# Four stacked graph layers on two interleaved graphs: slope moved into the activation, four rounds transposed on TensorE, separate buffers for the second output layer, new instruction order

**Trace summary.** How to read it: one execution, slowest core, us unless ns; L and a number is a source line. 1 busy time by engine, 2 the same in 40 slices (tenths; PEclk the granted TensorE clock), 3 DMA queues, 4 the chain that set the end, 5 groups by cost and what they waited for, 6 DMA issues and landing times. The chain is left out here.

```text
span 416.1 us, 4857 instructions; the slowest of 8 cores (404.4 to 416.1 us)
## 1 busy us (share of the span) xinstructions
PE 322.9 (78%) x1546; PEld 219.2 (53%) x1546; DVE 257.4 (62%) x627; ACT 197.8 (48%) x445; POOL 33.5 (8%) x35
## 2 busy tenths in 40 slices
PE   1799892895465566784968988999978999996970
PEld 1799750342122334362754745757845575684850
DVE  0280529866784975979298388752576839744136
ACT  1564214533343353753446459706485976225440
POOL 0110000000200000200200000002000011110032
PEclk9965997597667868898695999999989999998896
DMA  7992003638288344075412413400134221210001
GB/s 194 290 317 96 2 2 69 161 75 180 48 186 194 84 111 109 19 169 117 102 35 67 101 30 74 100 3 0 38 69 97 53 48 40 63 52 0 0 0 50
DMA packets 34328, 35.85 MB, mean 86 GB/s; under 512 B 4352, under 2 KB 32256, under 8 KB 33920
## 3 DMA queue, kind: packets, MB, share of 16 engines
q1 hardware_dynamic: 34304, 35.55, 34.7%
HBM read 9.32 MB, written 1.05 MB: 25 GB/s over the span
## 5 line engine op out<-in xcount | busy, mean ns | idle before, releaser
L749 PE MATMUL b_ring<-ptb,whb 128*128 128x512 f32 x128 | 61.0, 633 | 2.9 <-DMA ptb<-Sb 2.4
L954 ACT ACTIVATE Zg<-Zg,GQ 128x512 f32<-128x512 f32 x48 | 34.1, 711 | 47.5 <-DVE GQ L1181 47.5
L749 PEld LDWEIGHTS b_ring<-ptb,whb 128*128 128x128 f32 x128 | 25.5, 203 | 33.5 <-issue 33.0
L1193 DVE STREAM_TRANSPOSE Sg<-Zg 128x512 f32<-128x512 f32 x56 | 35.4, 679 | 5.3 <-DMA ptg<-Sg 5.2
L682 PE MATMUL b_ring<-W,xtb 128*128 128x258 f32 x128 | 33.9, 412 | 5.4 <-ACT whb L907 2.8
L1164 DVE SCALAR_TENSOR_TENSOR Zb<-Zb 128x512 f32<-128x512 f32 x32 | 23.2, 747 | 18.8 <-ACT Zb L922 18.8
L1181 DVE CUSTOM_DVE_ANT_1 Zg<-s_ring,mask 128x512 f32<-128x512 f32 x48 | 30.2, 681 | 3.3 <-PE s_ring L765 3.3
L682 PEld LDWEIGHTS b_ring<-W,xtb 128*128 128x128 f32 x128 | 25.4, 205 | 12.1 <-ACT whb L907 3.6
L692 PE MATMUL s_ring<-W,ht 128*128 128x258 f32 x128 | 28.7, 380 | 0.0
L1193 DVE STREAM_TRANSPOSE Sb<-Zb 128x512 f32<-128x512 f32 x40 | 25.3, 683 | 2.9 <-ACT Zb L930 2.8
L692 PEld LDWEIGHTS s_ring<-W,ht 128*128 128x128 f32 x128 | 24.2, 189 | 4.0 <-issue 0.5
(11 more groups left out here) (196 smaller groups left out, 615.6 us busy)
## 6 DMA issues: line engine op xcount, KB each, us to landing
ptg<-Sg SPq DMA_DIRECT2D x96, 128.0 KB, 2.7
ptb<-Sb SPq DMA_DIRECT2D x48, 128.0 KB, 2.7
ptg<-Sb SPq DMA_DIRECT2D x32, 128.0 KB, 2.7
W<-w_dram SPq DMA_DIRECT2D x2, 1024.0 KB, 14.1
ptb<-Sg SPq DMA_DIRECT2D x16, 128.0 KB, 2.6
xb<-x_dram SPq DMA_DIRECT2D x2, 512.0 KB, 7.1
Zb<-adj_dram SPq DMA_DIRECT2D x1, 1024.0 KB, 8.7
ht<-w3t_dram SPq DMA_DIRECT2D x1, 1024.0 KB, 10.3
```

Source lines behind the costliest of these rows:

```text
L749: last = pe.matmul(job.bank[:, :], whb[:, h % 2, j, k * P:(k + 1) * P], back_pt("b", b, h)[:, :, :, j, :].rearrange("p a t r -> p t a r"), ...
L954: act.activation(z, z, ACT.Exp, bias=GQ[:, q % 2, g:g + 1], scale=-1.0, accum_out=zs1[:, t, HG * m + g:HG * m + g + 1]).then_inc(probs["g" ...
L1193: dve.transpose(S[p][:, half, :, tile].rearrange("p c j r -> p c (j r)"), by_c(Z[p][:, t])).then_inc(turned(p, n, t)[0], 1)
```

**Old kernel.**

- time, median of 3 (lowest to highest): 428.27 us (427.96 to 447.55)
- span of the profiled execution, slowest core: 416.1 us
- spans of the 8 cores: 404.4 to 416.1 us
- mean granted clock, the two dies: 0.873 and 0.877
- PE busy: 322.9 us (78%)
- DVE busy: 257.4 us (62%)
- ACT busy: 197.8 us (48%)

**Task.**

```python
def gat(x, W, a, slope):                     # layers 0, 2, 3
    Wh = x @ W
    e = Wh @ a_src + (Wh @ a_dst).T          # 512 x 512 from two vectors
    e = where(e > 0, e, slope * e)           # leaky ReLU, slope 0.2, 0.2, 0.01
    return softmax(where(adj > 0, e, -inf)) @ Wh

x = ln(x + concat(gat(x, W0, a0, 0.2), x @ W0))            # 128 features each
q, k, v = x @ Wq.T + bq, x @ Wk.T + bk, x @ Wv.T + bv      # layer 1: 8 heads of 32
x = ln(x + softmax(where(adj > 0, q @ k.T / sqrt(32), -inf)) @ v @ Wo.T + bo)
x = ln(x + gat(x, W2, a2, 0.2))
h = elu(concat(gat(x, W3[i], a3[i], 0.01) for i in range(4)))   # layer 3: 4 heads of 256
o = elu(gat(h, W4, a4, 0.01))                                   # output layer
x = ln(x + ln(relu(o @ w1 + b1) @ w2 + b2 + o) * gamma + beta)
```

**Patch.**

1. `leaky` uses `ACT.Prelu` with the slope as `alpha` where it used `ACT.Identity`; the slope instruction of `maxima` on DVE (L1164) is gone.
2. `PE_ROUNDS = ((1, 3, 5, 7), ())`: rounds 1, 3, 5, 7 of graph 0 are transposed by PE into `b_ring` and copied to `ptg` by ACT, in a new stream `p`. For them DVE doesn't transpose and no blocks are moved by DMA. They read keys in natural order, which ACT writes a second time beside DVE's reordered keys.
3. Graph 1's output layer, feed-forward and store have buffers of their own: `whf` for `whc`, `xf` for `ob`, `xtg[1]` for `exc`, `xtf` and `xtb` for `hidden` and `xte`.
4. The steps are split into more streams (w: weight products and bias; p; y: value projection, and `qk` of the second half; h: head outputs of layer 1; u: projections; o: head outputs of layer 3), and `TURNS` is new for all engines.
5. The evacuation of `v` goes from DVE to ACT.
6. PE begins with 36 transposes of the identity that nothing reads.

```diff
+PE_ROUNDS = ((1, 3, 5, 7), ())
+def turned_by_pe(part, b, h):
+    return part in PE_TURNED or (part == "g" and h in PE_ROUNDS[b])
...
 HEADS = """
 ...
-b.1.1.g b.1.2.b b.1.3.g c.1.4.t
+b.1.1.g b.1.2.b b.1.3.g c.1.4.b
...
+WARM_UP = 36
...
+        natural_keys = xtb[:, :, :]
+        hidden, xte = (qkt[0][:, 0], xtf[:, :, :]), (qkt[0][:, 1], xtb[:, :, :])
+        outs = ob, xf
...
-            return {"f": whf[:, :, :], "b": whb[:, h % 2], "c": whc}[part], D
+            return {"f": whf[:, :, :], "b": whb[:, h % 2], "c": (whc, whf[:, :, :])[b]}[part], D
...
+            pe.wait_ge(s_id, 2)
+            for _ in range(WARM_UP):
+                pe.transpose(rings["x"][0][0][:, 0:P], ident[:, :], ident[:, :])
...
+            def turn_round(q, b):
+
+                for g in range(HG):
+                    job = jobs["p", b, "ptrans", q, g]
+                    pe.wait_ge(*probs["g"].at(b, HG * q + g + 1))
+                    free(job)
+                    for j in range(T):
+                        last = turn(job, j * P, zbuf("g", b, q)[:, g, j * P:(j + 1) * P])
+                    last.then_inc(job.full, 1)
+                    yield
...
-                    pe.matmul(job.bank[:, :], qkt[b][rows, 0, m, t * P:(t + 1) * P], qkt[b][rows, 1, m, :],
+                    keys = natural_keys[rows, m, :] if turned_by_pe("g", b, q) else qkt[b][rows, 1, m, :]
+                    pe.matmul(job.bank[:, :], qkt[b][rows, 0, m, t * P:(t + 1) * P], keys,
                               start=True, stop=True).then_inc(job.full, 1)
...
-                    act.activation(z[:, t, :], job.bank[:, :], ACT.Identity, bias=whs[:, t, n:n + 1]).then_inc(done, 1)
+                    act.activation(z[:, t, :], job.bank[:, :], ACT.Prelu, bias=whs[:, t, n:n + 1],
+                                   alpha=slope(part)).then_inc(done, 1)
...
+            def rows_of_round(q, b):
+
+                for g in range(HG):
+                    if g == 0 and (q >= T or later(b)):
+                        act.wait_ge(*tile_free(b, q))
+                    job = jobs["p", b, "ptrans", q, g]
+                    yield from evacuate(job, ptg[:, q % T, :, g],
+                                        job.bank[:, :].rearrange("p (j a r) -> p a j r", j=T, a=G4))
...
-                        dve.scalar_tensor_tensor(out=z[:, t, :], in0=z[:, t, :], scalar=a, in1=z[:, t, :],
-                                                 op0=ALU.mult, op1=ALU.max).then_inc(sloped[part].of(b), 1)
...
-                        for g in range(HG):
+                        for g in range(0 if turned_by_pe(part, b, h) else HG):
                             yield from turn_head(h, g, b)
```

More of the change, by code:

```diff
@@ L44, with output_stages, projection_stages, attention_stages @@
 ROUNDS = H1 // HG * T
-BIAS_ROUND = T
 def round_stages():
[L51 to L79, removed]
+    return [("norm", 0), ("xpose", 1), ("qk", 0)] + [("round", q) for q in range(ROUNDS)]
+def output_stages():
+    s = []
+    for m in range(K):
+        s += [("recip", m), ("hattn", m), ("zbc", m), ("hattn_rest", m), ("heads_out", m)]
+    return s + [("xbo", 1), ("oproj", 1), ("norm", 1)]
+def projection_stages():
+    return [("xbeta", 0), ("xpose", 0)] + [("wh", h) for h in range(H3)]
+def attention_stages():
+    return [(stage, h) for h in range(H3) for stage in ("fbc", "exp", "turn")]
+def head_output_stages():
+    return [(stage, h) for h in range(H3) for stage in ("zbc", "attn")]
 STAGES = {"a": [("xpose", 0), ("wh", 0), ("addh", 0), ("fbc", 0), ("exp", 0), ("ptrans", 0), ("attn", 0)],
           "g": round_stages(),
+          "p": [("turned", q) for q in range(ROUNDS)],
+          "y": [("v", 1), ("qk", 1)],
+          "h": output_stages(),
+          "w": [("first", 0), ("rest", 0), ("bias", 0)],
           "f": [("xpose", 2), ("wh", 9), ("fbc", 9), ("exp", 9), ("ptrans", 9), ("attn", 9), ("norm", 2)],
-          "b": back_stages(),
+          "u": projection_stages(),
+          "b": attention_stages(),
+          "o": head_output_stages(),
           "c": [("wh", 4), ("fbc", 4), ("exp", 4), ("ptrans", 4), ("attn", 4)],
@@ L147, in head_order @@
         yield (part, int(b), int(h)), pair
-def stage_list(engine, part):
-    return back_stages_dve() if (engine, part) == ("dve", "b") else STAGES[part]
 def take_turns(engine, steps):
-    parts = {(p, b): steps(p, b, stage_list(engine, p)) for p, b in PARTS}
+    parts = {(p, b): steps(home(p), b, STAGES[p]) for p, b in PARTS}
     for key in turns(engine):
@@ L160, in take_turns, with fillings @@
         assert next(steps_left, parts) is parts
+WARM_UP = 36
 RING_BANKS = {"s": 4, "x": 2, "b": 2}
 def ring_of(part, b, stage):
-    if part == "b" or (part, b) == ("f", 0):
+    if part in "bwp" or (part, b) == ("f", 0):
         return "b"
-    return "s" if (part, stage) == ("g", "zbc") or stage in ("wh", "qk", "scores", "attn") else "x"
+    return "s" if (part, stage) == ("h", "zbc") or stage in ("wh", "qk", "scores", "attn") else "x"
 def pipelined(part, b):
     return (part, b) == ("c", B - 1)
-WEIGHT_STEPS = (K * H3 + H3 * K) // 2
 EARLY_TILES = (1, T)
-def fillings(part, b):
-    for stage, h in STAGES[part]:
+def fillings(stream, b):
+    part = home(stream)
+    for stage, h in STAGES[stream]:
         if stage == "round":
             yield [("scores", h, g) for g in range(HG)]
+        elif stage == "turned":
+            for g in range(HG if turned_by_pe("g", b, h) else 0):
+                yield [("ptrans", h, g)]
         elif stage == "hattn_rest":
             yield []
+        elif stage == "rest":
+            yield [("products", 0, 0)]
+            yield from (2 * K - 1) * [[]]
+            yield [("products", 0, 1)]
+            yield from (2 * K - 1) * [[]]
+        elif stage == "bias":
+            yield [("columns", 0, 0)]
+            yield [("sum", 0, 0)]
         elif (part, stage) == ("c", "wh"):
@@ L309, in graph_layers @@
                .rearrange("p (t n) -> p t n", t=T))
-        exc = xtg[0].rearrange("p k n -> p (k n)")
+        exc = [x.rearrange("p k n -> p (k n)") for x in xtg]
         bv_rows, bv_columns = ex[:, 0:D], ex[:, D:2 * D]
@@ L390, in graph_layers @@
         number_in_s = {key: n for keys in users.values()
-                       for n, key in enumerate(key for key in keys if key[0] not in PE_TURNED)}
+                       for n, key in enumerate(key for key in keys if not turned_by_pe(*key))}
         def zbuf(part, b, h):
@@ L468, in attended, with tile_free @@
         def attended(b):
-            job = jobs["g", b, "hattn", K - 1, 0]
+            job = jobs["h", b, "hattn", K - 1, 0]
             return job.full, job.count
+        def tile_free(b, h):
+            m, t = divmod(h, T)
+            if t < HALF:
+                return half_attended.at(b, m)
+            outputs = jobs["h", b, "hattn", m - 1, 0] if m else jobs["h", b - 1, "hattn", K - 1, 0]
+            return outputs.full, outputs.count
         block = ctx.enter_context(nc.Block())
@@ L508, in steps @@
                 for stage, h in stages:
-                    if (part, stage, b) == ("g", "qk", 0):
+                    if (part, stage, h, b) == ("g", "qk", 0, 0):
                         late_loads()
                         yield
-                    if stage in ("turn", "round"):
+                    if stage in ("turn", "round") and not turned_by_pe(part, b, h):
                         n = turn_number(part, b, h)
@@ L519, in steps @@
                         else:
[L521 to L525, removed]
+                            if h >= T or later(b):
+                                sp.wait_ge(*tile_free(b, h))
                             dst = ptg[:, h % T]
@@ L618, in xpose @@
             def xpose(part, h, b):
-                src = xf if part == "f" else ob if part in "de" else xb[:, b]
+                src = xf if part == "f" else outs[b] if part in "de" else xb[:, b]
                 if part == "a":
                     pe.wait_ge(x_loaded[b], 16)
-                elif part == "b" and not later(b):
-                    pe.wait_ge(s_late_wa, 4)
                 if part in "de":
@@ L671, in wh @@
                         drained(jobs[part, b, "xpose", {"a": 0, "f": 2, "b": 0}[part], k])
-                if part != "b" and not later(b):
-                    pe.wait_ge(*((s_wa0, 2) if part == "a" else (s_late_wa, 4)))
+                if not later(b):
+                    if part == "a":
+                        drained(jobs["w", 0, "first", 0, 0])
+                    elif h in (0, 9):
+                        pe.wait_ge(*products(0))
                 n = projected(part, b, h)[1] + 2
@@ L694, in product @@
                     return last
+                if not later(b):
+                    pe.wait_ge(*products(1))
                 early = K * (H3 - 1)
@@ L771, in hattn @@
                 rounds = range(T * m + HALF * half, T * m + HALF * (half + 1))
-                last = {pair("g", b, q): q for q in rounds}
```

(100 more changed lines are left out.)

246 lines of the change are left out of this document (113 added, 133 removed), and 32 rows, old and new, of the table TURNS.

**Effect.** New time over old: 0.8437, so faster.

| | before | after |
|---|---|---|
| time, median | 428.19 us (427.96 to 447.55, 4 runs) | 361.22 us (360.69 to 361.64, 4 runs) |
| ratio | | 0.8437, 95% interval 0.8398 to 0.8476 |
| span of the profiled execution | 416.1 us | 359.2 us |
| spans of the 8 cores | 404.4 to 416.1 us | 355.9 to 359.2 us |
| PE busy | 322.9 us | 325.1 us |

The cores in the executions of one kernel fall into two groups by granted clock, 12 to 22 us apart; both medians are times of a core with the lower clock, while the profiled execution of the kernel before had no such core, so its span is 57 us above the later one where the medians are 67 apart. So a stage is compared fairly only at the same clock.

The account below looks back on a forecast made before the run. It took PE work alone to bound 336 to 378 us, and fixed-order dependences layer 1's rounds. Gains of 25, 8 and 8 us, 41 less 12 for new transposes, took 29 off 428: 399, taken as 402, range 386 to 421.

Parts of the forecast that it names:

- Layer 1's rounds: Three stretches of layer 1's rounds where PE idles 42 us in all; 60% taken as filled, 25 us.
- the stage after them, where f and b begin, and the tail: After layer 1's rounds and at the end, where graph 0's feed-forward can fill graph 1's waits: another 8 us gained.
- full of PE work: Most of the span from 250 us on; from 336 to 378 us PE busy 41.07 of 42 us.
- Perhaps 8 us from the higher clock that goes with a busier PE: In layer 1's rounds, a higher clock gives back perhaps 8 us of the 84 busy there.
- The 12 us of new transposes: On PE, 64 more transposes cost 12 us, set against the gains; 32 such had held it 6.1 us.
- ScalarE's 16 copies: On ACT, 16 more copies were to take about 11 us.
- VectorE's busy time: DVE loses the slope, about 39 us, and sixteen block transposes, 10.9 us, and comes to about 205 us.
- The counter-argument: Slope and block transposes mostly off the path, new PE and ACT work eats the gain: 424 us, within 2%; chance 0.13.

**Why the prediction was wrong.**

The main cause of the 67 us is the new order of steps with what came with it, 36 us, and then the work taken off VectorE, 30 us. With the slope and graph 0's block transposes both back on VectorE but the new order kept, the kernel took 391.6 us, against 361.2 with them gone and 427.3 before. Of each kernel's cores some are granted a clearly higher mean clock than the others; on those with the higher one the same two steps are 411.5 to 373.6 us and from there to 335 or 337 us, about 38 each. The slope, for its part, counts only because the order is new: with it gone and the old order kept the kernel took 423.6 us. The rounds were not moved alone under the old order. In the profiled executions TensorE's idle time fell from 93 to 34 us.

- **Direction: right.** Faster by more than 2% was forecast with 0.80.
- **Layer 1's rounds: nearly right in their sum, less so in their terms.** The forecast filled 25 us of TensorE's idle time, took 8 more from a higher clock and gave 12 for the new transposes: 21 us. The two rounds stages became 25.8 us shorter (60.0 to 46.5 and 65.0 to 52.7). In them 33 us of idle time were filled and TensorE's busy time grew by 7.6. The stretches of the forecast, 42 to 168 us, are not quite these stages, 62 to 187 us. And only about half of that gain came with the work: with all of it back on VectorE the two stages, on a core at the higher clock, took 111.4 us, against 125.0 before.
- **The step that failed: the 8 us for "the stage after them, where f and b begin, and the tail", and nothing at all for the rest of the span.** Nothing was set down for the start, and no reason given. Up to the first scores the kernel gained 20.5 us, and between the last scores and the first head product 12.6. What TensorE was busy with at the start was, for 14.1 us, one block of 72 two-column weight products, ahead of transposes that ScalarE waited for. Put back in a block in the changed kernel they cost 13.2 us (374.4 against 361.2), and about as much on cores of either clock (371.6 against 357.7, and 349.3 against 335 or 337). That is the largest piece of the new order that a run isolated.
- **The head stage, from the first product of layer 3's heads to the last, was put at nothing too, as "full of PE work", and it was not full.** In the kernel before it took 142.0 us at a clock of 0.97, with 9 us idle. The changed kernel, on a core at 1.00 in an execution without the 36 warm-up transposes, took 124.5 us for it. With all the work back on VectorE and the new order kept it was 138.1 us at 0.99, so most of this gain comes with the work. In the profiled execution of the changed kernel, where cores ran at 0.81 up to 252 us, it took 142.9 us, and the gain can't be seen.
- **"Perhaps 8 us from the higher clock that goes with a busier PE": right in graph 0's rounds, hardly in graph 1's.** In the profiled executions the clock rose from 0.72 to 0.96 there, and from 0.81 to 0.82 in graph 1's rounds. The 0.81 from 168 to 252 us is not a price of the change: with only the slope gone from the old kernel, two cores had 0.81 from 222 to 264 us as well. What the clock alone gave back no run tells.
- **"The 12 us of new transposes": the cost was real but not on the path.** 64 transposes added 10.8 us to their group's busy time, and taking them out (with VectorE doing the work) made the kernel 12.3 us slower, not faster. VectorE was then busy for 42.4 us of graph 0's rounds and TensorE for 40.6, where it had been 35.7 and 46.2. ScalarE's 16 copies took 9.0 us where 11 were reckoned, a figure for which the rows named there show nothing.
- **VectorE's busy time came to 213.7 us,** where 205 was forecast; the forecast's own terms give 207.5.
- **The counter-argument, that the slope was mostly off the path, was true of the old order only.** There taking it out relieved VectorE of 31 us and was worth 4. In the new order the slope costs 18.7 us by the medians: 14 by the medians of the cores with the lower clock, 11.4 on one core compared at 0.885 and 0.884, and 23 to 25 on cores with the higher clock. A likely reading is that engines which wait for each other in a fixed order hide such work, and that late tiles show once TensorE is busy for 142.3 of 142.9 us; no run tests it by itself.
- **The buffers for graph 1's output layer bring nothing visible at the end.** The tail after the last head product is 52 us before and 53 after. They weren't undone in a run.

The 36 us are split only in part: 13 us for the weight products and 2 us for the warm-up transposes at the head (363.2 us without them), if both are worth the same with the work back on VectorE. The other 21 us lie by the traces mostly between the two layers (35.0 to 22.4 us, and 23.0 with the work back) and in the rounds, but no run isolated which step moved did it. The old order with all of the work taken off VectorE, and the evacuation of `v` by ScalarE, weren't tried either.

**What to carry to other kernels.**

A slice in which TensorE is 90% busy is not yet a full slice: look which products it runs, who waits behind them, and whether they are needed now. Ask for each stage of the span, the first one too, what ends its last wait, before a sum is made from the stages that the change names. The worth of taking work off an engine depends on the order around it (here 4 us in the old order, 11 to 25 in the new), so it is worth trying a rejected offload again once the order is better. And before two stages are compared, look at the clock that each was granted: the largest stage here seemed unchanged (142.0 and 142.9 us) and was 17 us shorter at like clock.

**What the runs showed of the hardware.**

**The slope in ScalarE's activation cost it nothing.** `Prelu` on 24 tiles of 128 x 512 took 692 ns each in the changed kernel, where `Identity` on the same 24 tiles had taken 690.

**The clock fell while a block of narrow products ran, with the engine recorded as busy.** In the window of the block of weight products, TensorE is busy for all of 14.40 us and the granted clock is 0.57, close to the lower level of 1.2 GHz; in the same window of the changed kernel, with the 2-column products in pieces among wider work, it is 1.00, the level of 2.4 GHz. Before, then after (bounds and length in us; busy us of TensorE, its weight loads, VectorE, ScalarE, GpSimd; last the TensorE clock, the DMA share and GB/s):

```profile
21.30:35.70 14.40, 14.40 (x79) 14.40 (x77) 8.77 (x21) 6.72 (x16) 1.47 (x1) 0.57 0.91 288
```
```profile
21.30:35.70 14.40, 14.40 (x133) 14.34 (x131) 8.52 (x27) 9.43 (x21) 2.18 (x2) 1.00 0.84 257
```

The block put back into the changed kernel had 0.57 as well, so it goes with the block and not with the rest of the old kernel:

```profile
21.10:34.50 13.40, 13.40 (x75) 13.40 (x73) 0.00 (x0) 0.88 (x3) 0.00 (x0) 0.57 0.91 288
```

**A third rate under dense work.** From the chain of waits of the changed kernel, two groups of the same 16 head products:

```profile
163.31 8.40 PE b_ring L807 x16
...
290.70 6.87 PE b_ring L807 x16
```

The first took 8.40 us, in a stretch granted 0.81 with TensorE busy for 99%, the second 6.87 at full clock, a ratio of 0.818. Each of the 16 took 698 to 701 ns in the first and 592 to 595 in the second, so it is a steady rate and not a mixture of the two levels. It isn't fixed by the instructions: in the profiled execution without the warm-up the same stretch had 1.00 on core 2, and all eight cores ended at 335.0 to 341.0 us. The same stretch of the changed kernel, then of that one, both on core 2:

```profile
168.00:210.00 42.00, 41.69 (x142) 26.63 (x141) 20.74 (x55) 26.53 (x57) 1.02 (x1) 0.81 0.28 63
```
```profile
168.00:210.00 42.00, 41.60 (x172) 27.83 (x172) 25.75 (x68) 28.94 (x60) 1.02 (x1) 1.00 0.32 73
```

So about 20 us of the changed kernel's time are clock: 357.7 us against 334.6 and 337.2 on its own cores, 360.6 against 339.0 without the warm-up. The Trainium skill, "TensorE: Matmul & The Clock Gate", section "Seeing it yourself", tells of a peak-current limiter that takes a die to 13/16 of the clock (81.2%) once three of its cores run dense matmuls. The rate agrees, 0.818 by durations; that a whole die goes together does not hold in every execution here: in one of the changed kernel, cores 0 and 1 ended at 337.2 and 334.6 us with 0.958 and 0.963, while cores 2 and 3 of the same die had 0.885 and 0.889.
